# GpSimd's y sums in blocks of 512 columns, and another release of two x sums in the first image

## The chip, the cores and the metric

The kernel runs on one NeuronCore of one Trainium2 chip, in fp32 throughout. The metric is the device time of one execution in microseconds. Before the change it is 2624.86 us, the median of 3 runs (2623.23 to 2625.84).

## The reference

The inputs are 16 images `x` of 1024 channels by 32x32 = 1024 pixels, four weight matrices and a scale and a shift for each channel. For each image:

```
t = Wt x;  p = Wp x;  g = Wg x            # each 512x1024 times 1024x1024
att[o] = sum(a_o * p**o * g), o = 0..2    # three numbers over all of p and g
y = sum_o att[o] * a_o * t**o             # elementwise, 512x1024
z = Wz y                                  # 1024x512 times 512x1024
out = (z - mean(z)) / sqrt(var(z) + 1e-5) * gn_w + gn_b + x
```

## The kernel before, in words

**Two phases.** The first runs over all 16 images and gives p, g and from them `att`. The second runs over them again and gives t, y, z and the output. Every fp32 matmul is made of three (`three_pass`, L361 to L363): each operand is split into a high part, rounded to the matmul type, and a low part, the rest. ScalarE makes the high part (a CAST, as L539 for x in the first phase, L615 for x and L655 for y in the second), and VectorE the low part (a subtraction of two SBUF operands: L793, L919, L934). A matmul group starts when the low part is there.

**Sums in front of the products.** Both p, g and z are made of seven products of half matrices (`STAGES = 7`), whose right-hand operands are sums and differences of the four quarters of x or y. GpSimd makes these sums. In the first phase an image has four sums of four blocks of 128x512 (`b_sums`, L1196): R11, RT, R12 and RT again. In image 0 VectorE makes the first two itself and GpSimd only R12 (the third) and the second RT (the fourth). The third sum feeds the fourth product, the fourth sum the sixth. In image 0 VectorE also makes the weights' sums (L785) and their low parts (`a_split`, L780), between the splits of x, and the products' results are read from PSUM (L799, L811).

**The y sums.** In the second phase an image has four sums, each of both blocks at once, 128x1024 (`y_sums`, L1222): Y11 = Y12 - Y11, YT = Y22 - Y11, Y12 = Y22 - Y12, and after the split of the second product YT = Y21 - YT. The first waits for two blocks of Y12 from `u_to_w` (L927, counted by `w_ready`), the fourth for both low parts of the second product (`y_lo_ready`).

**The order on each engine in the second phase** is written out by hand, in `body`. For image b, PE does the second half of t (`t_group(b, 1)`), the first z product, the first half of t of the next image (`t_group(b + 1, 0)`, eight chunks of x, loaded and split in four pairs q = 0 to 3), and then the other six z products. While PE is in `t_group(b + 1, 0)`, VectorE does, in this order: `u_to_w` of Y12 and Y22 (L927 x4), the split of pair 1 (L919), of pair 2, one row of the last image's output (`scale`, L1018), the two low parts of the second z product (L934), the split of pair 3 (L919), the two of the third product, and three rows more. ScalarE does the matching casts, and between pair 2 and the second product's cast it finishes an output row (L675) and issues its DMA. GpSimd does the first three y sums at the start of this stretch and the fourth once the second product is split. The last image has no next t group: PE goes through the z products alone, and VectorE does output rows between their splits.

Semaphores count blocks. `z_order` gives the place of a product in the order of an image.

Of the kernel before, what the change touches and what calls it, by code (L numbers as in the profile page):

```python
# [17 lines left out]
SET = 4  # L18
# [9 lines left out]
STAGES = 7  # L28
KB = KX // 2
# [3 lines left out]
A_ORDER = (0, 1, 2, 3, 5, 4, 6)  # L33
AZ_ORDER = (0, 5, 1, 2, 6, 3, 4)
OPENS = (0, 1, 4)
KZ = KY // 2
# [5 lines left out]
def z_order(b):  # L42

    return (0, 2, 1, 3, 4, 5, 6) if isinstance(b, int) and b == NB - 1 else tuple(range(STAGES))
# [16 lines left out]
ALU = mybir.AluOpType  # L61
# [4 lines left out]
def rbf_nonlocal_block(nc, x, wt_t, wpg_t, wz, wz_t, gn_w, gn_b, out):  # L66
# [16 lines left out]
    with ctx:  # L83
# [49 lines left out]
        Y11, Y21 = [y_raw[:, 0:2, :], y_raw[:, 4:6, :]], [y_raw[:, 2:4, :], y_raw[:, 6:8, :]]  # L133
        Y12, Y22, YT = (y_raw[:, i:i + 2, :] for i in (8, 10, 12))
# [40 lines left out]
        a_lo_ready = sem("a_lo_ready")  # L175
# [334 lines left out]
        def _(act):  # L510
# [127 lines left out]
            def y_split(b, j, odd):  # L638

                at = z_order(b).index(j)  # L640
                for k in range(KZ):
                    if j in (0, 2):
                        act.wait_ge(w_ready, SET * 2 * b + j + k + 1)
                    elif j == 6:
                        act.wait_ge(w_ready, SET * (2 * b + 2))
                    else:
                        act.wait_ge(y_summed, 4 * b + {1: 2, 3: 3, 4: 1, 5: 4}[j])
                    if k == 0:

                        if isinstance(b, int) and STAGES * b + at < 2:  # L650
                            act.wait_ge(prod_done, SET * STAGES * NB)
                        else:
                            act.wait_ge(z_done, SET * (STAGES * b + at - 1))
                    slot = 2 * ((at + odd) % 2) + k
                    nc.scalar.copy(y_hi[:, slot, :], y_from(j, odd)[:, k, :]).then_inc(y_hi_ready, 1)  # L655
# [514 lines left out]
        @block.gpsimd  # L1170
        def _(pool):
            for j in range(3):
                nc.gpsimd.memset(alpha2[:, :, j:j + 1], ALPHA2[j])
            nc.gpsimd.memset(st[:, 4:5], 0.0)
            nc.gpsimd.memset(st[:, 7:8], -0.5)
            nc.gpsimd.memset(ones[:, :], 1.0).then_inc(consts_ready, 1)

            def channel_factors(b):

                pool.wait_ge(st_step, ST_STEPS * b + ST_STEPS)  # L1180
                if not (isinstance(b, int) and b == 0):
                    pool.wait_ge(fin_done, MZ * b)
                pool.sem_inc(pool_waited, 1)
                nc.gpsimd.tensor_tensor(st[:, 6:7], st[:, 5:6], st[:, 7:8], ALU.pow).then_inc(rstd_ready, 1)  # L1184
                pool.wait_ge(rstd_ready, b + 1)
                pool.sem_inc(pool_waited, 1)
                nc.gpsimd.tensor_scalar(scale_a[:, :], gnw[:, :], st[:, 6:7], 1.0, ALU.mult, ALU.mult)
                nc.gpsimd.tensor_scalar(shift_t[:, :], gnw[:, :], st[:, 6:7], st[:, 1:2],
                                        ALU.mult, ALU.mult).then_inc(shift_ready, 1)
                pool.wait_ge(shift_ready, b + 1)  # L1190
                pool.sem_inc(pool_waited, 1)
                nc.gpsimd.tensor_tensor(shift_b[:, :], shift_t[:, :], gnb[:, :], ALU.add).then_inc(ab_ready, 1)

            def b_sum(dst, in0, in1, k, op):
                d, i0, i1 = (flat_t[:, 4 * buf + k, :] for buf in (dst, in0, in1))
                nc.gpsimd.tensor_tensor(d, i0, i1, op).then_inc(b_summed, 1)  # L1196

            def b_sums(b):

                if isinstance(b, int):  # L1200
                    pool.wait_ge(b_lo_ready, KB * 3)
                else:
                    for k in range(KB):
                        pool.wait_ge(b_landed[R12], 16 * b + 16)
                        pool.wait_ge(b_lo_ready, KB * STAGES * b + k + 1)
                        b_sum(R11, R12, R11, k, ALU.subtract)
                        pool.wait_ge(b_landed[R22], 16 * b + 16)
                        pool.wait_ge(b_summed, 16 * b + 2 * k + 1)
                        b_sum(RT, R22, R11, k, ALU.subtract)
                for k in range(KB):  # L1210
                    pool.wait_ge(b_summed, 16 * b + 8)
                    b_sum(R12, R22, R12, k, ALU.subtract)
                for k in range(KB):
                    pool.wait_ge(b_landed[R21], 16 * b + 16)
                    pool.wait_ge(b_lo_ready, KB * (STAGES * b + 1) + k + 1)
                    b_sum(RT, R21, RT, k, ALU.subtract)

            b_sums(0)
            with pool.Fori(1, NB) as b:
                b_sums(b)  # L1220
            def y_sum(dst, in0, in1):
                nc.gpsimd.tensor_tensor(dst, in0, in1, ALU.subtract).then_inc(y_summed, 1)  # L1222

            def y_sums(b, odd):

                pool.wait_ge(w_ready, SET * (2 * b + 1) + 2)
                pool.wait_ge(y_lo_ready, KZ * STAGES * b + KZ)
                y_sum(Y11[odd], Y12, Y11[odd])
                pool.wait_ge(w_ready, SET * (2 * b + 2))
                pool.wait_ge(y_summed, 4 * b + 1)  # L1230
                y_sum(YT, Y22, Y11[odd])
                pool.wait_ge(y_summed, 4 * b + 2)
                y_sum(Y12, Y22, Y12)
                pool.wait_ge(y_lo_ready, KZ * (STAGES * b + z_order(b).index(1) + 1))
                y_sum(YT, Y21[odd], YT)

            y_sums(0, 0)
            pool.wait_ge(consts_ready, 1)
            pool.wait_ge(gn_landed, 32)
            channel_factors(0)  # L1240
            y_sums(1, 1)
            with pool.Fori(1, NB // 2 - 1) as c:
                channel_factors(2 * c - 1)
                y_sums(2 * c, 0)
                channel_factors(2 * c)
                y_sums(2 * c + 1, 1)
            channel_factors(LAST - 2)
            y_sums(LAST - 1, 0)
            channel_factors(LAST - 1)
            y_sums(LAST, 1)  # L1250

            pool.wait_ge(y_lo_ready, KZ * (STAGES * LAST + 4))
            for j in range(4, STAGES):
                for k in range(KZ):
                    slot = 2 * ((j + 1) % 2) + k
                    pool.wait_ge(y_hi_ready, KZ * (STAGES * LAST + j) + k + 1)
                    nc.gpsimd.tensor_tensor(y_lo[:, slot, :], (Y11[1], YT, Y22)[j - 4][:, k, :],
                                            y_hi[:, slot, :].bitcast(FP32), ALU.subtract).then_inc(y_lo_ready, 1)
            channel_factors(LAST)
# [31 lines left out]
```

## Time and profile before

| | |
|---|---|
| median of 3 runs | 2624.86 us |
| the profiled execution | 2623.92 us, span 2622.0 us |
| PE busy | 2553.6 us, 97% |
| VectorE busy | 1939.8 us, 74% |
| ScalarE busy | 877.4 us, 33% |
| GpSimd busy | 603.1 us, 23% |
| granted TensorE clock | 0.995 of full speed |
| end chain | PE 81%, DVE 10%, issue 4%, ACT 3% |

TensorE is the engine that is nearly always busy, so what counts is where it isn't. The profile names, for each wait of an engine, the instruction that ended it. The time outside the span of the profiled execution is 1.9 us.

### The profile page before, as it was taken

What the parts mean: (1) busy time and instruction counts of PE and PEld (TensorE: products, weight loads), DVE (VectorE), ACT (ScalarE), POOL (GpSimd) and SP (SyncE); (2) the same over time, 40 slices, a digit from 0 to 9 for tenths busy, and PEclk for the clock granted to TensorE, in tenths of its full rate; (3) what the DMA queues carried; (4) which work ended last, traced back from release to release, by engine and by line L of the source; (5) the groups of instructions that cost most, each with busy time, mean ns of one, the idle gap of its engine ahead of it and who ended that gap; (6) DMA issues with size and microseconds to landing.
All of it is one profiled execution on the core that took longest, in us unless ns stands there. A gap on an engine that the chain in (4) does not pass through costs nothing.

```text
span 2622.0 us, 34240 instructions
## 1 busy us (share of the span) xinstructions
PE 2553.6 (97%) x11202; PEld 2097.6 (80%) x11202; DVE 1939.8 (74%) x2807; ACT 877.4 (33%) x1295; POOL 603.1 (23%) x392
## 2 busy tenths in 40 slices
PE   7999999999999999999999999999999999999995
PEld 5888888888888888888888788887888878788884
DVE  8776667777666777766778777877778667777777
ACT  4222222222222222223433433344333433344333
POOL 2332234333223334321101111011101111011102
PEclk9999999999999999999999999999999999999998
DMA  4111111111111111112324543355334543345334
GB/s 161 49 49 65 65 48 64 48 48 48 64 64 48 64 48 48 48 64 88 115 102 145 193 154 131 118 177 181 125 129 146 193 147 132 125 177 178 128 145 161
DMA packets 111386, 280.57 MB, mean 107 GB/s; under 512 B 7840, under 2 KB 7840, under 8 KB 111264
## 3 DMA queue, kind: packets, MB, share of 16 engines
q1 hardware_dynamic: 93984, 216.04, 24.7%
q10 hardware_dynamic: 17280, 62.92, 6.1%
q8 instruction: 74, 1.21, 0.2%
q14 instruction: 48, 0.39, 0.1%
HBM read 211.82 MB, written 67.11 MB: 106 GB/s over the span
## 4 chain that ended last, share of the span: by engine, by line
PE 81%; DVE 10%; issue 4%; ACT 3%; ACTq 0%; DMA 0%; POOL 0%; DVEq 0%; SPq 0%; POOLq 0%
PE bank_a L361 14%; PE bank_a L363 14%; PE bank_a L362 14%; PE bank_b L361 13%; PE bank_b L363 13%; PE bank_b L362 13%; DVE x_lo L919 2%; DVE stats L969 2%; DVE flat_t L811 1%; ACT x_hi L615 1%; DVE split_b L793 1%; DVE z_sb L958 1%; DVE fin L1018 1%; ACT fin L675 1%; ACT y_hi L655 0%
## 5 line engine op out<-in xcount | busy, mean ns | idle before, releaser
L793 DVE TENSOR_TENSOR split_b<-flat_t,split_b 128x512 fp32r<-128x512 f32 x448 | 405.3, 912 | 336.9 <-ACT split_b L539 336.9
L1196 POOL TENSOR_TENSOR flat_t<-flat_t 128x512 f32<-128x512 f32 x248 | 405.4, 1656 | 783.8 <-DVE split_b L793 760.3
L539 ACT CAST split_b<-flat_t 128x512 fp32r<-128x512 f32 x448 | 279.8, 625 | 876.3 <-PE bank_a L363 430.8
L361 PE MATMUL bank_a<-split_b,split_a 128*128 128x512 f32 x768 | 301.3, 392 | 10.2 <-DVE split_b L793 6.9
L361 PE MATMUL bank_b<-split_b,split_a 128*128 128x512 f32 x768 | 300.4, 391 | 5.2 <-DVE split_a L780 3.5
L362 PE MATMUL bank_a<-split_b,split_a 128*128 128x512 f32 x768 | 300.4, 391 | 0.0
L363 PE MATMUL bank_a<-split_b,split_a 128*128 128x512 f32 x768 | 300.2, 391 | 0.0
L362 PE MATMUL bank_b<-split_b,split_a 128*128 128x512 f32 x768 | 298.9, 389 | 0.0
L363 PE MATMUL bank_b<-split_b,split_a 128*128 128x512 f32 x768 | 298.9, 389 | 0.0
L919 DVE TENSOR_TENSOR x_lo<-x_raw,x_hi 128x1024 fp32r<-128x1024 f32 x128 | 216.7, 1693 | 92.3 <-ACT x_hi L615 92.2
L1222 POOL TENSOR_TENSOR y_raw<-y_raw 128x1024 f32<-128x1024 f32 x64 | 167.9, 2623 | 365.9 <-DVE y_raw L927 268.6
L615 ACT CAST x_hi<-x_raw 128x1024 fp32r<-128x1024 f32 x128 | 135.1, 1056 | 343.6 <-PE bank_a L363 180.6
L811 DVE SCALAR_TENSOR_TENSOR flat_t<-flat_t 128x512 f32<-128x512 f32 x192 | 239.0, 1282 | 0.1
L655 ACT CAST y_hi<-y_raw 128x512 fp32r<-128x512 f32 x224 | 128.2, 621 | 265.7 <-PE bank_a L363 128.3
L361 PE MATMUL bank_b<-x_hi,w_hi 128*128 128x512 f32 x512 | 201.8, 394 | 11.6 <-DVE x_lo L919 11.5
L361 PE MATMUL bank_a<-x_hi,w_hi 128*128 128x512 f32 x512 | 201.5, 394 | 8.3 <-DVE x_lo L919 8.3
L675 ACT ACTIVATE fin<-fin,shift_b 128x1024 f32<-128x1024 f32 x120 | 138.6, 1155 | 190.0 <-DVE fin L1018 164.1
L1184 POOL TENSOR_TENSOR st<-st 128x1 f32<-128x1 f32 x16 | 8.9, 556 | 834.4 <-DVE st L993 834.4
L363 PE MATMUL bank_a<-x_hi,w_lo 128*128 128x512 f32 x512 | 199.6, 390 | 0.0
L363 PE MATMUL bank_b<-x_hi,w_lo 128*128 128x512 f32 x512 | 199.5, 390 | 0.0
L362 PE MATMUL bank_b<-x_lo,w_hi 128*128 128x512 f32 x512 | 199.4, 389 | 0.0
L362 PE MATMUL bank_a<-x_lo,w_hi 128*128 128x512 f32 x512 | 199.4, 389 | 0.0
(121 smaller groups left out, 4899.7 us busy)
## 6 DMA issues: line engine op xcount, KB each, us to landing
x_raw<-in_x_dram SPq DMA_DIRECT2D x132, 512.0 KB, 3.7
flat_t<-in_x_dram SPq DMA_DIRECT2D x61, 1024.0 KB, 4.9
fin<-in_x_dram SPq DMA_DIRECT2D x120, 512.0 KB, 5.2
out_dram<-fin ACTq DMA_DIRECT2D x116, 512.0 KB, 3.5
flat_t<-in_x_dram SPq DMA_DIRECT2D x4, 512.0 KB, 9.4
flat_t<-in_wpg_t_dram SPq DMA_DIRECT2D x4, 512.0 KB, 10.2
z_sb<-in_wt_t_dram SPq DMA_DIRECT2D x4, 512.0 KB, 5.2
z_sb<-in_wz_t_dram SPq DMA_DIRECT2D x4, 512.0 KB, 6.6
```

The costliest lines, as they stand in the source:

```text
L361: nc.tensor.matmul(bank, hi_w, hi_x, start=first, stop=False, skip_group_check=resumed)
L362: nc.tensor.matmul(bank, hi_w, lo_x, start=False, stop=False, skip_group_check=resumed)
L363: return nc.tensor.matmul(bank, lo_w, hi_x, start=False, stop=last, skip_group_check=resumed)
L539: nc.scalar.copy(b_hi[:, k, :], flat_t[:, 4 * B_FROM[j] + k, :]).then_inc(b_hi_ready, 1)
L615: nc.scalar.copy(x_hi[:, at:at + 2, :], x_raw[:, q % 2, :, :]).then_inc(x_hi_ready, 1)
L655: nc.scalar.copy(y_hi[:, slot, :], y_from(j, odd)[:, k, :]).then_inc(y_hi_ready, 1)
L675: nc.scalar.activation(row, row, ACT.Identity, bias=shift_b[:, m:m + 1]).then_inc(fin_done, 1)
L793: nc.vector.tensor_tensor(b_lo[:, k, :], flat_t[:, 4 * B_FROM[j] + k, :], b_hi[:, k, :].bitcast(FP32), ALU.subtract).then_inc(b_lo_ready, 1)
L811: nc.vector.scalar_tensor_tensor(out=tmp_b[:, n, :], in0=p_in, scalar=1.0, in1=g_in, op0=ALU.mult, op1=ALU.mult, accum_out=att_part[:, ord ...
L919: nc.vector.tensor_tensor(x_lo[:, at:at + 2, :], x_raw[:, q % 2, :, :], x_hi[:, at:at + 2, :].bitcast(FP32), ALU.subtract).then_inc(x_lo_r ...
L1196: nc.gpsimd.tensor_tensor(d, i0, i1, op).then_inc(b_summed, 1)
L1222: nc.gpsimd.tensor_tensor(dst, in0, in1, ALU.subtract).then_inc(y_summed, 1)
```

## The change

GpSimd's four y sums of 128x1024 become eight of 128x512. Each block waits for the blocks that it reads alone, and `y_summed` counts 8 for an image where it counted 4. ScalarE's cast of a block of y waits for that block's sum alone. In image 0 the third x sum is released by 9 low parts of x (the first of the third product) where it was 12 (all four), and its fourth x sum by 24 low parts of the weights as well, which are there once the `a_split` of a22 and of s1 are through (VectorE, in the loop's stage 3).

```
-                        act.wait_ge(y_summed, 4 * b + {1: 2, 3: 3, 4: 1, 5: 4}[j])
+                        act.wait_ge(y_summed, 8 * b + {1: 2, 3: 4, 4: 0, 5: 6}[j] + k + 1)
...
                 if isinstance(b, int):
-                    pool.wait_ge(b_lo_ready, KB * 3)
+                    pool.wait_ge(b_lo_ready, KB * 2 + 1)
...
+                if isinstance(b, int):
+                    pool.wait_ge(a_lo_ready, KB * A_ORDER.index(4) + KB)
                 for k in range(KB):
                     pool.wait_ge(b_landed[R21], 16 * b + 16)
...
-            def y_sum(dst, in0, in1):
-                nc.gpsimd.tensor_tensor(dst, in0, in1, ALU.subtract).then_inc(y_summed, 1)
+            def y_sum(dst, in0, in1, k):
+                nc.gpsimd.tensor_tensor(dst[:, k, :], in0[:, k, :], in1[:, k, :], ALU.subtract).then_inc(y_summed, 1)
...
-                pool.wait_ge(w_ready, SET * (2 * b + 1) + 2)
-                pool.wait_ge(y_lo_ready, KZ * STAGES * b + KZ)
-                y_sum(Y11[odd], Y12, Y11[odd])
-                pool.wait_ge(w_ready, SET * (2 * b + 2))
-                pool.wait_ge(y_summed, 4 * b + 1)
-                y_sum(YT, Y22, Y11[odd])
-                pool.wait_ge(y_summed, 4 * b + 2)
-                y_sum(Y12, Y22, Y12)
-                pool.wait_ge(y_lo_ready, KZ * (STAGES * b + z_order(b).index(1) + 1))
-                y_sum(YT, Y21[odd], YT)
+                for k in range(KZ):
+                    pool.wait_ge(w_ready, SET * (2 * b + 1) + k + 1)
+                    pool.wait_ge(y_lo_ready, KZ * STAGES * b + k + 1)
+                    y_sum(Y11[odd], Y12, Y11[odd], k)
+                for k in range(KZ):
+                    pool.wait_ge(w_ready, SET * (2 * b + 1) + KZ + k + 1)
+                    pool.wait_ge(y_summed, 8 * b + k + 1)
+                    y_sum(YT, Y22, Y11[odd], k)
+                for k in range(KZ):
+                    pool.wait_ge(y_summed, 8 * b + k + 1)
+                    y_sum(Y12, Y22, Y12, k)
+                for k in range(KZ):
+                    pool.wait_ge(y_lo_ready, KZ * (STAGES * b + z_order(b).index(1)) + k + 1)
+                    y_sum(YT, Y21[odd], YT, k)
```

The instructions of PE and VectorE stand as before. On GpSimd, at the y sums of an image (`y_raw` holds all quarters of y), before:

```order
L1222 TENSOR_TENSOR y_raw<-y_raw 128x1024 [waits y_lo_ready,w_ready]
L1222 TENSOR_TENSOR y_raw<-y_raw 128x1024 [waits y_summed,w_ready]
L1222 TENSOR_TENSOR y_raw<-y_raw 128x1024 [waits y_summed]
L1222 TENSOR_TENSOR y_raw<-y_raw 128x1024 [waits y_lo_ready]
L1184 TENSOR_TENSOR st<-st 128x1 [waits st_step,consts_ready,gn_landed]
```

and after the change:

```order
L1224 TENSOR_TENSOR y_raw<-y_raw 128x512 [waits y_lo_ready,w_ready] x2
L1224 TENSOR_TENSOR y_raw<-y_raw 128x512 [waits y_summed,w_ready] x2
L1224 TENSOR_TENSOR y_raw<-y_raw 128x512 [waits y_summed] x2
L1224 TENSOR_TENSOR y_raw<-y_raw 128x512 [waits y_lo_ready] x2
L1184 TENSOR_TENSOR st<-st 128x1 [waits st_step,consts_ready,gn_landed]
```

The same columns are covered by twice as many instructions, in the same order. On GpSimd in image 0 (`flat_t` holds the quarters of x), the change gives:

```order
L1176 MEMSET ones 128x128
L1196 ISA
L1196 TENSOR_TENSOR flat_t<-flat_t 128x512 [waits b_summed,b_lo_ready]
L1196 TENSOR_TENSOR flat_t<-flat_t 128x512 [waits b_summed] x3
L1196 TENSOR_TENSOR flat_t<-flat_t 128x512 [waits b_lo_ready,b_landed2,a_lo_ready]
L1196 TENSOR_TENSOR flat_t<-flat_t 128x512 [waits b_lo_ready,b_landed2] x3
```

The first block of the fourth sum has got the wait on the weights' low parts; nothing has changed its place.

## Rows read from the trace of the kernel before

**Rows 1.** Waits of PE over the span: released by, us, times, longest us.

```profile
PE bank_b L361 <- DVE x_lo L919: 11.5, 8, 1.8
PE bank_a L404 <- DVE mean_var L978: 10.1, 6, 6.4
PE bank_a L361 <- DVE x_lo L919: 8.3, 7, 1.5
...
PE bank_a L361 <- DVE flat_t L811: 3.2, 1, 3.2
PE bank_b L361 <- DVE z_sb L958: 2.5, 1, 2.5
PE bank_a L361 <- DVE y_lo L934: 1.4, 1, 1.4
```

**Rows 2.** L361 from 1390 to 2500 us: idle time before it, times.

```profile
  DVE x_lo L919: 18.9, 14
```

**Rows 3.** Timeline of VectorE, 1628 to 1650 us: start, length, and idle before.

```profile
1628.44 2.71 DVE L927 TENSOR_TENSOR y_raw<-bank_b,y_raw 128x512 f32<-128x512 f32 x4 [3.89 <-ACT y_raw L632]
1631.40 2.08 DVE L919 TENSOR_TENSOR x_lo<-x_raw,x_hi 128x1024 fp32r<-128x1024 f32 x1 [0.25 <-ACT x_hi L615]
1636.52 2.77 DVE L919 TENSOR_TENSOR x_lo<-x_raw,x_hi 128x1024 fp32r<-128x1024 f32 x1 [3.04 <-ACT x_hi L615]
1639.22 1.27 DVE L1018 SCALAR_TENSOR_TENSOR fin<-z_sb,scale_a,fin 128x1024 f32<-128x1024 f32 x1
1643.04 1.29 DVE L934 TENSOR_TENSOR y_lo<-y_raw,y_hi 128x512 fp32r<-128x512 f32 x2 [2.55 <-ACT y_hi L655]
1644.51 3.37 DVE L919 TENSOR_TENSOR x_lo<-x_raw,x_hi 128x1024 fp32r<-128x1024 f32 x1 [0.18 <-ACT x_hi L615]
```

**Rows 4.** Timeline of GpSimd, the same stretch.

```profile
1629.98 8.24 POOL L1222 TENSOR_TENSOR y_raw<-y_raw 128x1024 f32<-128x1024 f32 x3 [11.56 <-DVE y_raw L927]
1644.41 2.39 POOL L1222 TENSOR_TENSOR y_raw<-y_raw 128x1024 f32<-128x1024 f32 x1 [6.19 <-DVE y_lo L934]
```

**Rows 5.** Timeline of PE, 1645.4 to 1648.6 us.

```profile
1645.66 0.39 PE L362 MATMUL bank_b<-x_lo,w_hi 128*128 128x512 f32 x1
1645.89 0.39 PE L363 MATMUL bank_b<-x_hi,w_lo 128*128 128x512 f32 x1
1647.93 0.50 PE L361 MATMUL bank_b<-x_hi,w_hi 128*128 128x512 f32 x1 [1.66 <-DVE x_lo L919]
1648.27 0.40 PE L362 MATMUL bank_b<-x_lo,w_hi 128*128 128x512 f32 x1
```

**Rows 6.** Timeline of ScalarE, 1639 to 1646 us.

```profile
1642.38 1.14 ACT L655 CAST y_hi<-y_raw 128x512 fp32r<-128x512 f32 x2 [0.70 <-ACT fin L675]
1643.43 1.05 ACT L615 CAST x_hi<-x_raw 128x1024 fp32r<-128x1024 f32 x1
```

**Rows 7.** L919 over the span: count, ns min/median/max, first and last start.

```profile
L919 DVE TENSOR_TENSOR x_lo<-x_raw,x_hi x128: 1215/1224/3385, 1238.1 to 2540.8; 128x1024 fp32r<-128x1024 f32 x128
```

**Rows 8.** Timeline of VectorE in image 0.

```profile
39.00 2.49 DVE L785 TENSOR_TENSOR sums_b<-flat_t,sums_b 128x512 f32<-128x512 f32 x4
41.41 2.49 DVE L780 TENSOR_TENSOR split_a<-sums_a,split_a 128x512 fp32r<-128x512 f32 x4
...
51.84 5.78 DVE L780 TENSOR_TENSOR split_a<-flat_t,split_a 128x512 fp32r<-128x512 f32 x4
57.55 2.48 DVE L780 TENSOR_TENSOR split_a<-sums_a,split_a 128x512 fp32r<-128x512 f32 x4
```

**Rows 9.** Timeline of GpSimd, windows 39:45, 51.4:56.3 and 2573:2575.5.

```profile
39.16 5.89 POOL L1196 TENSOR_TENSOR flat_t<-flat_t 128x512 f32<-128x512 f32 x1 [38.04 <-DVE split_b L793]
...
51.33 5.15 POOL L1196 TENSOR_TENSOR flat_t<-flat_t 128x512 f32<-128x512 f32 x3
...
2573.44 2.52 POOL L1257 TENSOR_TENSOR y_lo<-y_raw,y_hi 128x512 fp32r<-128x512 f32 x2 [5.07 <-ACT y_hi L655]
```

**Rows 10.** PE in image 0, and its next z product after 1655 us.

```profile
46.95 0.47 PE L361 MATMUL bank_b<-split_b,split_a 128*128 128x512 f32 x1 [0.22 <-issue]
...
63.21 0.47 PE L361 MATMUL bank_a<-split_b,split_a 128*128 128x512 f32 x1 [3.17 <-DVE flat_t L811]
...
1658.99 0.39 PE L361 MATMUL bank_b<-y_hi,wz_split 128*128 128x512 f32 x1
```

**Rows 11.** VectorE, window 1656:1659: the u of the next image read out.

```profile
1656.71 2.70 DVE L927 TENSOR_TENSOR y_raw<-bank_b,y_raw 128x512 f32<-128x512 f32 x4 [4.04 <-ACT y_raw L632]
```

## The prediction

> **What bounds the kernel.** I read the busy shares first: PE is busy 97% of the span, so only its waits can be won. The list of PE's waits [rows 1] is next. The largest entry is one kind: matmuls of t wait for L919, VectorE's low part of a pair of x chunks, 19.8 us in 15 waits. mean_var's 10.1 us is mostly one wait of 6.4 at the very end, behind the last image's statistics, which no sum touches. Between 1390 and 2500 us there are 14 waits for L919, 18.9 us [rows 2], so about 1.35 us for each image.
>
> The timelines of one such image show where they come from. The split of pair 3 starts at 1644.51 and takes 3.37 us [rows 3], where the same instruction takes 1.22 in the median [rows 7]. At 1644.41 GpSimd had begun the fourth y sum, 2.39 us long [rows 4]. The split ends at 1647.88, 1.08 after the sum: it stood still until the sum was over and then did its work. PE's next matmul starts at 1647.93, after 1.66 us idle [rows 5]. The second operand pair of the split lies in SBUF, like the sum's. L927, with one operand from PSUM, keeps its pace beside the sums (2.71 us for four, [rows 3], while the first sum runs from 1629.98 [rows 4]). So: a VectorE instruction with two SBUF operands and a GpSimd sum take turns, and a turn is a whole instruction. What a turn costs VectorE: 3.37 - 1.22 = 2.15 us for a sum of 1024 columns; for one of 512, four splits took 5.78 us beside GpSimd and 2.48 alone [rows 8], of which three were held up: 3.30 / 3 = 1.10 us.
>
> **The y sums as blocks, steady part.** Eight sums of 512 for four of 1024. Alone, two blocks take 2.52 us [rows 9] against 2.39 for one sum [rows 4], 0.13 more on an engine that is idle 77% of the span, and its waits are for others: nothing. What changes is the turn in front of pair 3. The fourth sum's first block is released by the first low part of the second product, done at 1643.04 + 0.69 = 1643.73. It gets its turn when the second low part ends (1644.33) and ends some 1.15 later, at 1645.5. The split of pair 3, waiting since 1644.51, is next, and ends 1.08 later, at 1646.56, in place of 1647.88. The second block goes after it, in front of the third product's low parts; PE wants these two products later.
>
> PE could have started at 1645.89 + 0.23 = 1646.12 (0.23 is the step between matmuls in [rows 5]). What it loses now is 1.81 from start to start, and 0.11 and some hundredths in the slower steps right after (0.34 for 0.23): a listed wait of 1.66 costs 1.92 to 1.96. So 14 waits of 18.9 us cost 18.9 + 14 x 0.26 = 22.5 us. Of that 0.44 plus a restart of 0.1 would stay with a split that ends at 1646.56. But the split itself comes earlier. Its chain is: third sum over, pair 2 split (ends 1639.29), output row, row finished, cast of y (1642.38), cast of pair 3 (1643.43) [rows 3, 6]. With blocks the first sum starts one L927 earlier (2.71 / 4 = 0.67), and pair 2 has only the last block of the third sum before it: 0.4 to 1.6 us earlier. The images alternate between a wait of about 1.65 and one of about 1.3, and the shorter ones go wholly. I leave 0.3 in half of the images, 2 us together: **20.5 us gained**. Bounds: 22.5 (all), and 22.5 - 14 x 0.54 = 15.
>
> Behind the wait, PE comes 1.9 us earlier to the second next z product (1658.99 [rows 10]), which needs the bank that L927 clears, the first at 1656.71 + 0.69 = 1657.40 [rows 11]: 1.6 us of slack. The rows in front of L927 (ScalarE's finishing of three output rows) come some 0.6 earlier too. I count no new wait, and make it a rival.
>
> **Last image.** PE waits 1.4, 0.9 and 2.5 us there; VectorE is the one that is late, with splits and output rows between turns. The turns take as long in sum; only the first comes 0.67 us earlier, and the first split waits for half a sum. **0.7 us gained**, between 0 and 1.4 (the first wait, [rows 1]).
>
> **Image 0.** Two edits that act on one stretch. GpSimd's very first sum took 5.89 us, from 39.16 to 45.05 [rows 9]. During it eight VectorE instructions with two SBUF operands ran at full pace (2.49 us for four, twice, [rows 8]), though at 51.33 both engines wait in turn (5.15 for three sums beside the 5.78 for four splits, [rows 8, 9]). Two readings. (a) The first sum has 4.6 us (5.89 less 1.29, half of 2.52 and a little) in which it isn't reading yet: then a release at 35.5 (the first low part of the third product) gives a first block at 41.4 rather than 45.05, and GpSimd's four turns now fall on VectorE's weight sums and splits from 40.2 on, 4 x 1.10 = 4.4 us. VectorE reaches L799 at 48.2 in place of 43.81, and the fourth product starts at 49.6, 2.65 later than 46.95 [rows 10]. (b) VectorE's unbroken row of instructions kept GpSimd out; then the earlier release moves nothing.
>
> The Trainium skill, GPSIMD Engine Reference, section Instruction dispatch, says that the first call to a freshly loaded GpSimd kernel pays an instruction load of about 6 us that no instruction of the profile shows. The row of 5.89 fits that in kind; it makes (a) the likelier to me, and by its figure the first block would be ready at 42.8 and the rest of (a) the same.
>
> The fourth sum goes behind the two weight splits: 8 splits then take 4.96 where they took 8.26 (5.78 + 2.48): 3.3 us earlier to L811, for which PE waited 3.17 at 63.21 [rows 8, 10]. Against that its turns now fall on the four L793 between the L811. In (a): L793 done at 53.1, weight splits at 57.9, third L811 with two part turns at 62.1, the fourth needed 0.25 after. PE starts at 62.15 for 63.21 and waits 0.25 once: 0.8 gained. In (b): weight splits at 56.7, PE at 61.0 and limited by the fourth L811: 2.2 gained. If each L793 waits a whole turn, the fourth L811 comes at 65.4, 0.9 lost. **0.8 us gained**, between 2.2 and -0.9. The load of the next R21, which waits for the fourth sum, is issued some 8 us later, at 65, for a split at about 140: covered.
>
> **Sum.** 20.5 + 0.7 + 0.8 = 22.0 us off the profiled execution's 2623.92: 2601.9. The median of the runs is 0.9 higher: **2603 us**. Its own bounds: 22.5 + 1.4 + 2.2 = 26.1 gained, 2598.8; 15 + 0 - 0.9 = 14.1 gained, 2610.8.
>
> **Rivals.**
> *Both blocks go first.* The second block is released at 1644.33, as the whole sum is now, 0.1 us before the split of pair 3 starts. If its place is counted from its release, VectorE is held for both, and only the earlier chain is left: some 0.5 us for each of 14 images, 7 us, with 1.5 for the rest: 2616.4. Against it: at 51.33 GpSimd's three sums were all released long before, and VectorE still got a turn after each [rows 8, 9]. The Trainium skill, SBUF, section Who interferes with whom, says that issue order decides who blocks and that the one issued first has the pair for the whole instruction. Read with the block's release as its issue, that is this rival; read with its start, it is my forecast.
> *The bank clearing takes the wait's place.* L927 has 1.6 us of slack against the 1.9 that PE gains. If ScalarE's rows come no earlier (they wait for a DMA issue each), 0.3 to 0.4 is lost in each image and the new wait restarts PE at a price of 0.1 to 0.2: 22.5 becomes 17.5, 2606.
> *Nothing but image 0 moves.* The split of pair 3 is as late as now, since the order of turns sets it elsewhere: 2623 to 2625. The timeline speaks against it, since the split ends 1.08 after the sum.
> *Slower.* If a turn of a small sum isn't 1.10 but the whole contended length, 5.15 / 3 = 1.72, and VectorE waits two of them before pair 3, it is held 3.4 in place of 2.15: 1.2 us more in each of 14 images, 2624.9 + 17 = 2642. It decides from two turns in front that are longer than 1.08 each, what they are now together. The 1.10 of [rows 8] includes all waiting, and so speaks against it.
>
> **How the numbers follow.** Forecast 0.65, bank clearing 0.12, both blocks first 0.14, nothing 0.05, slower 0.04. A measurement of this kernel can tell about 0.2%, 5.2 us, from no change. The first three are faster by more than that: 0.91; nothing is 0.05, slower 0.04. The range goes from 2598, the forecast's best, to 2617, which takes in the third case.
>
> **What would show it.** After the change: waits of PE for L919 between 1390 and 2500 us of 0 to 4 us rather than 18.9, L919's longest near 2.3 us rather than 3.39, sums of about 1.3 us and 1.7 where contended. In image 0: the first sum starting at 35.5 and still near 5.9 long, the eight weight splits at 0.6 each, PE's wait for L811 mostly gone but a wait of 2 to 3 us before the fourth product; if (b), the first sum ends at 45.05 still. I am wrong if L919 of pair 3 stays at 3.4 us, or if PE shows a new wait for L927 of over 1 us.

## The result, and the profile after

The changed kernel takes 2598.31 us, the median of 4 runs (2597.78 to 2598.48), against 2624.05 us for the kernel before (4 runs, 2622.76 to 2625.84): a ratio of 0.9901, with a 95% interval of 0.9884 to 0.9918. That is 25.7 us less; on another chip it was 24.0 less (experiment 8). The forecast was 2603, with a range of 2598 to 2617, so the result lies 0.3 us inside the range's lower end.

The list of PE's waits after the change (released by; us, times, longest):

```profile
PE bank_a L404 <- DVE mean_var L978: 9.7, 6, 6.4
PE bank_a L361 <- DVE split_b L793: 6.9, 2, 5.6
PE bank_b L361 <- DVE split_a L780: 3.9, 4, 1.1
PE bank_b L361 <- DVE z_sb L958: 3.5, 1, 3.5
PE bank_b L361 <- DVE split_b L793: 2.6, 1, 2.6
PE bank_b L361 <- DVE x_lo L919: 1.0, 1, 1.0
PE bank_a L361 <- DVE y_lo L934: 0.9, 1, 0.9
```

The two entries for L919 have become one wait of 1.0 us, which lies at 1276.7, ahead of the first y sum; the 14 waits of [rows 2] are gone. What mean_var costs is nearly as it was (10.1 before). New is 2.6 us for L793, in image 0, and L811 is no longer there. In the last image the wait of 1.4 for L934 is gone, and the one for L958 has grown from 2.5 to 3.5.

VectorE's timeline in the image that answers to [rows 3]:

```profile
1622.16 2.70 DVE L927 TENSOR_TENSOR y_raw<-bank_b,y_raw 128x512 f32<-128x512 f32 x4 [3.88 <-ACT y_raw L632]
1625.10 1.55 DVE L919 TENSOR_TENSOR x_lo<-x_raw,x_hi 128x1024 fp32r<-128x1024 f32 x1 [0.24 <-ACT x_hi L615]
1630.24 1.22 DVE L919 TENSOR_TENSOR x_lo<-x_raw,x_hi 128x1024 fp32r<-128x1024 f32 x1 [3.58 <-ACT x_hi L615]
1631.38 2.31 DVE L1018 SCALAR_TENSOR_TENSOR fin<-z_sb,scale_a,fin 128x1024 f32<-128x1024 f32 x1
1636.23 1.29 DVE L934 TENSOR_TENSOR y_lo<-y_raw,y_hi 128x512 fp32r<-128x512 f32 x2 [2.54 <-ACT y_hi L655]
1637.71 2.06 DVE L919 TENSOR_TENSOR x_lo<-x_raw,x_hi 128x1024 fp32r<-128x1024 f32 x1 [0.18 <-ACT x_hi L615]
1639.70 2.38 DVE L934 TENSOR_TENSOR y_lo<-y_raw,y_hi 128x512 fp32r<-128x512 f32 x2
```

GpSimd's timeline in the same stretch, to be held against [rows 4] (the last line is the first block of the pair above it, by itself), and PE's, against [rows 5]:

```profile
1623.02 9.59 POOL L1224 TENSOR_TENSOR y_raw<-y_raw 128x512 f32<-128x512 f32 x6 [10.88 <-DVE y_raw L927]
1637.01 3.92 POOL L1224 TENSOR_TENSOR y_raw<-y_raw 128x512 f32<-128x512 f32 x2 [4.39 <-DVE y_lo L934]
...
1637.01 1.68 POOL L1224 TENSOR_TENSOR y_raw<-y_raw 128x512 f32<-128x512 f32 x1 [4.39 <-DVE y_lo L934]
```

```profile
1639.61 0.39 PE L363 MATMUL bank_b<-x_hi,w_lo 128*128 128x512 f32 x1
1639.84 0.49 PE L361 MATMUL bank_b<-x_hi,w_hi 128*128 128x512 f32 x1
1640.16 0.39 PE L362 MATMUL bank_b<-x_lo,w_hi 128*128 128x512 f32 x1
```

Pair 3's split (1637.71) takes 2.06 us where it took 3.37. It stands still for what is left of the first block, which ends at 1638.69, and does its work between the two, 1.08 us later; the price has moved to the L934 behind it, 2.38 us for two instead of 1.29, which nobody waits for. PE goes from 1639.61 to 1639.84 without a gap. It is a close thing: the split ends at 1639.77.

**Where the time went.** I compared when PE starts its n-th matmul in the two traces. The shift, after less before, at places named by the time before:

```
at us        36     47     65     75   1390   2495   2580    end
shift us  +0.34  +2.99  -0.84  -1.89  -2.18 -24.42 -25.04 -25.55
```

The 0.34 at the start is the landing of the first loads (the start-up, in what follows); it goes from -0.7 to 0.5 over all the runs below. So image 0 gave 2.2 us, the steady part of the second phase (1390 to 2495 us) 22.2 and the last image 0.6; 0.3 came in small steps over the first phase and 0.5 behind the last matmul.

The kernel before was traced once, and three of the experiments (6, 7 and 11) leave its second phase as it is, so their shifts show how far a trace moves by itself:

- Over the first phase they shift by -0.3 to -0.4 us too, so that 0.3 isn't the change's.
- Over the steady part they shift by -0.8, +0.9 and -0.5, so a figure of that part is good to about 0.9 us.
- In the last image they shift by -1.6 to -1.7. Their granted clock there is 1.00 from 2570 to 2580 us, where the trace of the kernel before has 0.83. The 0.6 of the change holds only between traces with the same clock: the changed kernel, experiment 8 and experiment 9 all give 0.6, at 0.93 from 2540 to 2566. Experiment 10, at 1.00, gives 2.2, again 0.6 more than the three. Experiments 1, 2 and 12, at 0.87, lose 0.3 to 0.6.
- Behind the start of the last matmul all four traces with the old y sums take 17.7 to 17.8 us, and all ten with blocks among them 17.2. So the 0.5 goes with the change; why, I don't know.

### The profile page after: what moved, and what is told of

Its sections match the earlier page's. It is cut to its first block, busy times and chain, and to the rows that moved or that the text cites. A ratio compares the mean times of both kernels' runs of the same rounds, so it can differ in the third digit from the quotient of the medians.

```text
span 2596.5 us, 34330 instructions
## 1 busy us (share of the span) xinstructions
PE 2550.0 (98%) x11202; PEld 2098.6 (81%) x11202; DVE 1920.3 (74%) x2807; ACT 876.1 (34%) x1295; POOL 639.4 (25%) x456
## 4 chain that ended last, share of the span: by engine, by line
PE 90%; DVE 6%; issue 1%; ACT 1%; DVEq 0%; POOL 0%; ACTq 0%; POOLq 0%
PE bank_a L361 15%; PE bank_a L363 15%; PE bank_a L362 15%; PE bank_b L361 15%; PE bank_b L363 15%; PE bank_b L362 15%; DVE stats L969 2%; DVE z_sb L958 1%; DVE flat_t L811 0%; DVE y_lo L934 0%; DVE split_b L793 0%; DVE x_raw L1018 0%; DVE y_raw L1018 0%; DVE y_raw L927 0%; DVE fin L1018 0%
## 5 line engine op out<-in xcount | busy, mean ns | idle before, releaser
L793 DVE TENSOR_TENSOR split_b<-flat_t,split_b 128x512 fp32r<-128x512 f32 x448 | 407.5, 917 | 333.9 <-ACT split_b L539 333.9
L1196 POOL TENSOR_TENSOR flat_t<-flat_t 128x512 f32<-128x512 f32 x248 | 404.8, 1655 | 782.3 <-DVE split_b L793 741.1
L361 PE MATMUL bank_a<-split_b,split_a 128*128 128x512 f32 x768 | 301.0, 392 | 7.1 <-DVE split_b L793 6.9
L361 PE MATMUL bank_b<-split_b,split_a 128*128 128x512 f32 x768 | 300.8, 392 | 6.5 <-DVE split_a L780 3.9
L1224 POOL TENSOR_TENSOR y_raw<-y_raw 128x512 f32<-128x512 f32 x128 | 204.8, 1631 | 334.8 <-DVE y_raw L927 257.2
L919 DVE TENSOR_TENSOR x_lo<-x_raw,x_hi 128x1024 fp32r<-128x1024 f32 x128 | 178.7, 1396 | 100.9 <-ACT x_hi L615 100.8
L811 DVE SCALAR_TENSOR_TENSOR flat_t<-flat_t 128x512 f32<-128x512 f32 x192 | 238.9, 1281 | 0.1
L361 PE MATMUL bank_b<-x_hi,w_hi 128*128 128x512 f32 x512 | 201.6, 394 | 1.1 <-DVE x_lo L919 1.0
L934 DVE TENSOR_TENSOR y_lo<-y_raw,y_hi 128x512 fp32r<-128x512 f32 x218 | 164.6, 773 | 49.1 <-ACT y_hi L655 49.1
L361 PE MATMUL bank_a<-x_hi,w_hi 128*128 128x512 f32 x512 | 200.7, 392 | 0.0
```

The costliest lines, as they stand in the source:

```text
L361: nc.tensor.matmul(bank, hi_w, hi_x, start=first, stop=False, skip_group_check=resumed)
L793: nc.vector.tensor_tensor(b_lo[:, k, :], flat_t[:, 4 * B_FROM[j] + k, :], b_hi[:, k, :].bitcast(FP32), ALU.subtract).then_inc(b_lo_ready, 1)
L811: nc.vector.scalar_tensor_tensor(out=tmp_b[:, n, :], in0=p_in, scalar=1.0, in1=g_in, op0=ALU.mult, op1=ALU.mult, accum_out=att_part[:, ord ...
L919: nc.vector.tensor_tensor(x_lo[:, at:at + 2, :], x_raw[:, q % 2, :, :], x_hi[:, at:at + 2, :].bitcast(FP32), ALU.subtract).then_inc(x_lo_r ...
L934: nc.vector.tensor_tensor(y_lo[:, slot, :], raw[:, k, :], y_hi[:, slot, :].bitcast(FP32), ALU.subtract).then_inc(y_lo_ready, 1)
L1224: nc.gpsimd.tensor_tensor(dst[:, k, :], in0[:, k, :], in1[:, k, :], ALU.subtract).then_inc(y_summed, 1)
```

## The experiments

All are compared with the kernel before on the same chip, whose median there is given each time. Shifts of PE are against the trace of the kernel before, as above. Image 0's gain is the shift at 75 us less that at 36. Where an experiment was executed once, its time has no interval and only its trace is used.

**1. The y blocks alone.**

```
-                    pool.wait_ge(b_lo_ready, KB * 2 + 1)
+                    pool.wait_ge(b_lo_ready, KB * 3)
...
-                if isinstance(b, int):
-                    pool.wait_ge(a_lo_ready, KB * A_ORDER.index(4) + KB)
```

> The changed kernel with image 0's releases as they were before: only the y sums are in blocks. The trace after the change has PE 2.2 us earlier out of image 0 and 22.2 us earlier over the steady part. If the two parts add up: 2600.5 us, and PE shows no wait for L919 after 1390 us. If the y blocks alone need image 0's head start (they should not): 2605 or more. If image 0's releases are what PE lost on rather than gained by: under 2598.

2600.45 us against 2622.23 (ratio 0.9917, 0.9900 to 0.9933). PE shifts by 22.4 us between 1390 and 2495 and by nothing in image 0, with no wait for L919 from 1388 to 2495 us. The parts add up.

**2. Without the earlier third x sum.**

```
-                    pool.wait_ge(b_lo_ready, KB * 2 + 1)
+                    pool.wait_ge(b_lo_ready, KB * 3)
```

> The changed kernel with the third x sum of image 0 released at 12 low parts again; only the fourth x sum's new wait stays. Theory: the earlier third sum costs VectorE its four turns in front of the fourth product (PE's wait of 2.57 us at 49.94 and the half clock behind it), and all of image 0's gain comes from the weight splits that run at full pace. Then the fourth product starts near 46.95 as before, the weight splits end near 56.7, PE waits at most 1 us for L811 and its clock stays whole: 1.5 to 2 us less than the changed kernel, 2596.5. Rival: the two releases only work together, since the first sum takes 5.9 us when it is released at 39.16: 2598 to 2600.

2596.81 us against 2622.23 (0.9903, 0.9886 to 0.9919). In its trace the fourth product of image 0 starts as early as before and the fifth waits 0.60 us for L811 in place of 3.17 [rows 10]:

```profile
47.20 0.47 PE L361 MATMUL bank_b<-split_b,split_a 128*128 128x512 f32 x1 [0.21 <-issue]
60.87 0.47 PE L361 MATMUL bank_a<-split_b,split_a 128*128 128x512 f32 x1 [0.60 <-DVE flat_t L811]
```

Image 0 gives 3.9 us: 2.6 is the earlier start of the fifth product, and 1.3 is won behind it, where the granted clock stays at 1.00 and was 0.50 in the kernel before. The earlier third sum is the half of the change that costs.

**3. The first three y sums in blocks, the fourth whole.**

```
+            def y_whole(dst, in0, in1):
+                nc.gpsimd.tensor_tensor(dst, in0, in1, ALU.subtract).then_inc(y_summed, 2)
...
-                for k in range(KZ):
-                    pool.wait_ge(y_lo_ready, KZ * (STAGES * b + z_order(b).index(1)) + k + 1)
-                    y_sum(YT, Y21[odd], YT, k)
+                pool.wait_ge(y_lo_ready, KZ * (STAGES * b + z_order(b).index(1) + 1))
+                y_whole(YT, Y21[odd], YT)
```

> The changed kernel with the fourth y sum whole again (128x1024, released by both low parts); the first three stay in blocks. Theory of turns, as predicted (the turn in front of pair 3 is the gain, the chain gives 0.4 to 0.5 us an image): L919's longest stays at 3.4 us, PE keeps about 1 us in each image: 2611. Rival: the chain of casts and splits in front of pair 3 comes 1.5 us earlier (it does in the trace after the change, 9.3 us from the first L927 to the end of pair 2's split, where it was 10.9), and that alone hides the turn of 2.15: PE waits 0 to 0.3 us, 2599 to 2601.

2614.51 us against 2622.23 (0.9971, 0.9961 to 0.9982). VectorE's timeline has the long split again, and L361's idle time from 1388 to 2495 us is mostly back:

```profile
1640.64 3.45 DVE L919 TENSOR_TENSOR x_lo<-x_raw,x_hi 128x1024 fp32r<-128x1024 f32 x1 [0.18 <-ACT x_hi L615]
...
  DVE x_lo L919: 13.4, 12
```

PE gains 6.2 us in the steady part, 0.44 an image. The theory of turns holds. Its number, 2611, was 3.5 too low: I had put what an image keeps at 1 us, and the 12 waits cost 16 us together (22.2 less 6.2), 1.1 each as listed and the rest in the slow steps behind each wait. That is 2 of the 3.5; the rest I can't place. The rival mistook what it saw: pair 2's split does end 1.5 us earlier, but the output row behind it (L1018) now stands in the last block's turn (2.31 us above, 1.27 in [rows 3]) and gives 1.0 back.

**4. The fourth y sum in blocks, the first three whole** (`y_whole` as in experiment 3).

```
...
-                for k in range(KZ):
-                    pool.wait_ge(w_ready, SET * (2 * b + 1) + k + 1)
-                    pool.wait_ge(y_lo_ready, KZ * STAGES * b + k + 1)
-                    y_sum(Y11[odd], Y12, Y11[odd], k)
...
+                pool.wait_ge(w_ready, SET * (2 * b + 1) + 2)
+                pool.wait_ge(y_lo_ready, KZ * STAGES * b + KZ)
+                y_whole(Y11[odd], Y12, Y11[odd])
...
```

> The changed kernel with the first three y sums whole again and the fourth in blocks. Theory of turns: pair 3's split ends 1.3 us earlier than in the kernel before; it is 0.4 us late in every second image and in time in the others: 2602 to 2604. Rival, that the chain is the cause: pair 3's split stands where it stood, 2615 to 2620.

2604.13 us against 2622.23 (0.9933, 0.9917 to 0.9950). VectorE, PE, and L361's idle time from 1388 to 2495 us:

```profile
1638.83 2.05 DVE L919 TENSOR_TENSOR x_lo<-x_raw,x_hi 128x1024 fp32r<-128x1024 f32 x1 [0.18 <-ACT x_hi L615]
...
1640.94 0.50 PE L361 MATMUL bank_b<-x_hi,w_hi 128*128 128x512 f32 x1 [0.44 <-DVE x_lo L919]
...
  DVE x_lo L919: 3.0, 7
```

The split is short, and PE waits 0.44 us in every second image, as worked out. The steady part gives 17.1 us. With experiment 3's 6.2 that is 23.3, for 22.2 of both at once, which is as near as such figures are good: the turn in front of pair 3 is about three quarters of the gain, the chain the rest. Whether the chain gains by the earlier release of the first three sums or by their shorter turns wasn't tried apart.

**5. The third x sum early, the fourth right behind it** (one execution).

```
-                if isinstance(b, int):
-                    pool.wait_ge(a_lo_ready, KB * A_ORDER.index(4) + KB)
```

> The changed kernel without the fourth x sum's new wait in image 0: GpSimd makes eight x sums in a row from 35.9 us. Theory: each takes a turn of 1.10 us from VectorE; from 35.9 to 49.5 us VectorE loses eight turns in front of L799, so the fourth product starts 4.4 us later than the changed kernel's 49.94, at 54; the weight splits then run alone. PE leaves image 0 2 to 3 us later than in the changed kernel: 2600.5 to 2601.5. Rival: VectorE has room and only the order changes: 2598 to 2599.

2604.63 us against 2624.24. PE, and a line of busy times behind its wait. Such a line has the stretch and its length, the busy time of PE, its weight loads, VectorE, ScalarE and GpSimd, each with the number of instructions, and then the granted clock (PEclk), DMA share and GB/s:

```profile
54.19 0.77 PE L361 MATMUL bank_b<-split_b,split_a 128*128 128x512 f32 x1 [6.24 <-DVE split_b L793]
...
54.20:59.60 5.40, 5.40 (x13) 4.24 (x14) 5.40 (x10) 0.00 (x0) 0.00 (x0) 0.50 0.06 4
```

The fourth product starts where eight turns put it. But image 0 now loses 2.6 us against the kernel before, 4.8 against the changed kernel, where I had said 2 to 3: the fourth product starts 4.6 us later than in the changed kernel (start-up taken off), and until 80 us PE has no further wait in which that could be made up. PE is at 1.2 GHz (PEclk 0.50) all through the stretch shown.

**6. A small GpSimd tensor_tensor ahead of the first x sum** (one execution). On the kernel before (PE's first use of `ones` then waits for `ones_ready`):

```
...
+            pool.wait_ge(consts_ready, 1)
+            nc.gpsimd.tensor_tensor(ones[:, 0:64], ones[:, 0:64], ones[:, 64:128], ALU.mult).then_inc(ones_ready, 1)
```

> The kernel before with one small extra GpSimd tensor_tensor (128x64 of ones times ones) at the very start, so that the first x sum at 39 us is no longer the first instruction of its kind. If the 5.89 us of that sum is a cost of first use: the sum takes 1.3 to 1.8 us, VectorE's four weight sums and four splits from 39.0 on take 4.4 us longer together, and the fourth product starts 2 to 3 us later. If GpSimd is kept out by VectorE's row of instructions: the sum takes 5.9 us again and ends at 45.05, and nothing moves (2624).

2622.53 us against 2624.24. GpSimd:

```profile
1.21 0.32 POOL L1179 TENSOR_TENSOR ones<-ones 128x64 f32<-128x64 f32 x1
39.30 5.89 POOL L1199 TENSOR_TENSOR flat_t<-flat_t 128x512 f32<-128x512 f32 x1 [37.77 <-DVE split_b L794]
```

The extra instruction takes 0.32 us and the first sum 5.89 all the same. First use of such an instruction isn't the cause.

**7. The third x sum released by 11 low parts** (one execution). On the kernel before:

```
-                    pool.wait_ge(b_lo_ready, KB * 3)
+                    pool.wait_ge(b_lo_ready, KB * 3 - 1)
```

> The kernel before with the third x sum of image 0 released by 11 low parts rather than 12, so some 1.2 us earlier, at 38 us, between L793 and L780. If what keeps GpSimd out is the row of four L785, which wait for nothing: the first sum now takes a turn before it (1.7 us), and the next ones either go on in turn or are the ones kept out. If any VectorE instruction that is ready ahead of time keeps it out: the first sum lasts from 38 to 45.05, 7.1 us. In both cases the time is within 1.5 us of 2624.

2624.37 us against 2624.24. GpSimd's first sum, then VectorE:

```profile
37.28 1.68 POOL L1196 TENSOR_TENSOR flat_t<-flat_t 128x512 f32<-128x512 f32 x1 [36.15 <-DVE split_b L793]
...
39.43 6.89 DVE L785 TENSOR_TENSOR sums_b<-flat_t,sums_b 128x512 f32<-128x512 f32 x4
```

Released two VectorE instructions earlier, the same first sum gets its turn, and the four L785, which let nobody in before, alternate with the next sums. The time of one execution says little here: in the trace the fourth product starts 7.2 us late and image 0 loses 2.2 us, and 1.6 come back in the last image, where the clock is whole.

**8 and 9. The changed kernel and experiment 2's kernel side by side on one chip.**

> The changed kernel once more, on the same chip and in the same rounds as the next one: 25 to 26 us under the kernel before.

> The changed kernel with the third x sum of image 0 released at 12 low parts, as in the second experiment, now beside the changed kernel. In the trace of that one PE left image 0 3.9 us earlier than in the kernel before, and 2.2 us earlier in the changed kernel's. If that holds: 1.7 us less than the changed kernel, in every pair of medians. If the difference of the traces was one execution's luck with the clock: within 0.5 us of the changed kernel.

The kernel before takes 2621.43 us here (7 runs), the changed one 2597.40 (2597.13 to 2597.78; 0.9906, 0.9890 to 0.9923), and the one without the earlier third sum 2596.72 (2595.66 to 2597.66; 0.9904, 0.9887 to 0.9920). In the traces image 0 gives 2.2 and 3.9 us, the same as the first time for each. The medians are 0.7 apart and the runs overlap: the 1.7 us in image 0 is shown by the traces, that it shortens the whole by as much isn't (0.6 of it is given back in the steady part of these two traces, whose code there is the same).

In experiment 8 the clock stayed whole behind the wait of 2.58 us at 49.7, and PE left image 0 at the same place, 2.2 us ahead: it then waited 0.6 us at 62.4, which it did not do when the clock had been cut.

**10. The fourth y sum's first block released as late as the whole sum was.** On the changed kernel:

```
-                    pool.wait_ge(y_lo_ready, KZ * (STAGES * b + z_order(b).index(1)) + k + 1)
+                    pool.wait_ge(y_lo_ready, KZ * (STAGES * b + z_order(b).index(1)) + KZ)
```

> The changed kernel, but the first block of the fourth y sum waits for both low parts of the second product, as the whole sum did. It is then released some 0.1 us before pair 3's split starts. Theory of turns (the split, once waiting, goes between the two blocks): pair 3's split takes 2.1 to 2.3 us and ends at most 0.2 us later than in the changed kernel: within 1 us of it. Rival, both blocks go first: the split takes 3.4 us again and PE waits 1.0 to 1.3 us in each image: 2612 to 2616.

2598.68 us against 2621.43 (0.9915, 0.9898 to 0.9931), 1.3 above experiment 8, where I had said within 1. The steady part gives 21.1 us in its trace, and 21.7 to 22.9 in the seven traces with the changed kernel's y sums. VectorE:

```profile
1638.07 2.27 DVE L919 TENSOR_TENSOR x_lo<-x_raw,x_hi 128x1024 fp32r<-128x1024 f32 x1 [0.18 <-ACT x_hi L615]
1640.27 1.77 DVE L934 TENSOR_TENSOR y_lo<-y_raw,y_hi 128x512 fp32r<-128x512 f32 x1
```

The split goes between the blocks also when both are released before it starts. Both blocks first is refuted; the length of one turn is what matters, and the earlier release of this block is worth about 1 us at most.

**11. Waits in VectorE's row** (one execution). On the kernel before, in front of each of the four L785:

```
+                            dve.wait_ge(p1_copied, k + 1)
```

> The kernel before with a wait in front of each of the four L785 of image 0 on a semaphore of ScalarE that has long been reached, so that no VectorE instruction in the row of eight is without a wait. If it is the lack of waits in that row that keeps GpSimd's first sum out: the sum takes 1.3 to 1.8 us, the three next ones take turns, and the fourth product starts 2 to 3 us later, with PE's clock cut behind that wait. If not: 5.9 us again, ending near 45.05.

2622.72 us against 2621.43.

```profile
39.29 5.88 POOL L1197 TENSOR_TENSOR flat_t<-flat_t 128x512 f32<-128x512 f32 x1 [38.16 <-DVE split_b L793]
```

Instructions without a wait are not what keeps GpSimd out.

**12. One block of the third x sum early, three at the old place.** On the changed kernel:

```
                 for k in range(KB):
+                    if isinstance(b, int) and k == 1:
+                        pool.wait_ge(b_lo_ready, KB * 3)
                     pool.wait_ge(b_summed, 16 * b + 8)
```

> The changed kernel, but in image 0 only the first block of the third x sum is released at 9 low parts, the other three at 12. If GpSimd is kept out by the row of four L785 and four L780 whenever a sum starts inside it: block 0 runs from 35.9 to 37.6 and costs VectorE one turn of 1.10; block 1 starts inside the row, lasts over 4 us and ends near 46.2; the fourth product starts at 46.6 without the waits of 0.2, 0.6 and 0.7 us, and PE leaves image 0 0.5 to 1.5 us earlier than in the ninth experiment: 24.5 to 27 us under the kernel before on this chip. If what was kept out was only GpSimd's first x sum, whatever runs beside it: block 0 is short, and block 1 takes its turn too, 1.7 us, so VectorE loses four turns again, the fourth product starts 2 to 3 us late, and the time is that of the changed kernel.

2598.07 us against 2621.57 (0.9908, 0.9895 to 0.9922). GpSimd, then VectorE:

```profile
35.54 1.68 POOL L1196 TENSOR_TENSOR flat_t<-flat_t 128x512 f32<-128x512 f32 x1 [34.41 <-DVE split_b L793]
40.26 5.08 POOL L1196 TENSOR_TENSOR flat_t<-flat_t 128x512 f32<-128x512 f32 x3 [3.03 <-DVE split_b L793]
...
40.10 5.78 DVE L785 TENSOR_TENSOR sums_b<-flat_t,sums_b 128x512 f32<-128x512 f32 x4
```

Block 1 starts 0.16 us into the first L785, as the first sum of the kernel before does, and gets its turn behind it: the three blocks take 5.08 us together. So a row of such instructions doesn't keep out every sum that starts in it. Image 0 gives 2.2 us, as in the changed kernel: the second branch of the expectation.

## Why the prediction was right, point by point

*The number.* 4.7 us too high. The profiled execution gained 25.4 us where the sum had 22.0: 1.7 of the difference is the steady part, 1.4 image 0 and 0.5 the end behind the last matmul, which the sum lacked; the start-up and other small terms take a little back. Another 1.1 is the step from the profiled execution to the median, put at +0.9 and measured at -0.2. That the result fell inside the range owes something to luck: experiment 8, the same kernel, took 2597.40 on a chip where the kernel before was faster too.

*What bounds it, and the y blocks.* Right, and by the mechanism stated. VectorE's subtractions of two SBUF operands and GpSimd's sums take turns, and a turn is one instruction. A turn costs VectorE 2.15 us for 1024 columns and 1.10 for 512. The split of 3.45 us in experiment 3 fits, and so does the one of 2.06 here: 0.98 was left of the first block, and it ended 1.08 later. Experiment 3 gives the whole turn back and most of the wait with it, experiment 4 takes the turn away and all but 3.0 us of the waits. The Trainium skill, SBUF, section Who interferes with whom, states that a VectorE instruction with two SBUF inputs contends with a GpSimd one that reads SBUF; that the first to issue holds the shared pair for the whole instruction it says of VectorE's two-port modes. The traces show the whole instruction for these subtractions too. On who is next they say more than the page: a VectorE instruction that has begun to wait goes ahead of GpSimd's next one, even if that was released earlier (experiment 10).

*The size.* The steady part was put at 20.5 us and gave 22.2, good to about 0.9. The term that was off is the 2 us left in every second image: there the turn and the earlier chain together end the split just in time (17.6 us from the first L927, where PE needs it at 17.7). Each alone fell out as worked out: 0.44 us of wait with the turn alone, 0.44 us an image for the chain alone. That a listed wait costs 0.26 more than it says came true too: 14 waits of 18.9 us gave back 22.2, 0.24 each more than listed.

*Bank clearing.* The slack of 1.6 us was enough; no wait for L927 appeared. The rival's price was worked out too low by its own terms: 0.3 to 0.4 us and a restart of 0.1 to 0.2 in each of 14 images make 22.5 into 14 to 17, not 17.5.

*Last image.* Put at 0.7, measured 0.6 between traces with the same granted clock there. The clock, which this term left out, moves that stretch by more than the change does.

*Image 0.* Put at 0.8, measured 2.2. That this is the upper bound of the prediction is chance, since the bound was worked out for reading (b), which did not come about. Two steps failed. The first is reading (a), that the first sum needs 4.6 us before it reads. After the change it takes 1.68:

```profile
35.89 1.68 POOL L1196 TENSOR_TENSOR flat_t<-flat_t 128x512 f32<-128x512 f32 x1 [34.76 <-DVE split_b L793]
```

So the four turns came at once and fell on the splits of the third product, not on the weight sums. As they are still four turns in front of L799, the start of the fourth product was forecast rightly (2.65 us late with the start-up taken off), and that of the fifth nearly: 0.9 us earlier for 0.8 (-0.58 at 63.21 us, and 0.34 of start-up). The wrong reading did not touch the number. The Trainium skill, GPSIMD Engine Reference, section Instruction dispatch, gives about 6 us for a first call to a freshly loaded kernel; no run here shows that for these sums, and experiment 6 speaks against it (0.32 us for the program's first such instruction). I let that section of the Trainium skill raise the chance of the wrong reading. Reading (b) as I put it falls as well: the earlier release did move the sums, and rows of ready VectorE instructions kept GpSimd out in one place only.

The second is the clock, which the sum left out. In the kernel before PE ran at 1.2 GHz behind its wait of 3.17 us at 63.21 (granted clock, column PEclk):

```profile
64.20:67.60 3.40, 3.40 (x9) 2.63 (x8) 3.40 (x8) 0.00 (x0) 0.00 (x0) 0.50 0.40 89
```

In the trace after the change the wait had moved to the fourth product, 2.57 us, and the cut with it:

```profile
49.94 0.47 PE L361 MATMUL bank_b<-split_b,split_a 128*128 128x512 f32 x1 [2.57 <-DVE split_b L793]
...
50.50:53.90 3.40, 3.40 (x10) 2.66 (x9) 3.40 (x6) 1.75 (x4) 0.00 (x0) 0.50 0.00 0
62.50:66.00 3.50, 3.50 (x15) 2.51 (x15) 3.50 (x6) 0.63 (x2) 2.23 (x2) 1.00 0.02 5
```

There it costs nothing, since PE would have had to wait for L811 at 62.4 anyway (experiment 8, without the cut, comes out at the same place). Before, nothing behind it absorbed it: the shift grows from -0.58 at the fifth product's start (63.21) to -1.89 at 68 us, where the stretch at 0.50 is over, and stays there. Those 1.3 us are the clock's part, and with the 0.9 above they make the 2.2. The direction of the two edits was only half seen: the later fourth sum gives 3.9 us, the earlier third takes 1.7 back (experiments 2 and 9).

Both figures are taken against one trace of the kernel before, and its clock isn't the same each time. Here are the lines of busy times from 63 to 69 us in that trace and in experiment 6's, whose wait for L811 is the same:

```profile
63.00:69.00 6.00, 5.79 (x19) 4.63 (x20) 5.36 (x12) 0.62 (x1) 0.00 (x0) 0.72 0.63 202
...
63.00:69.00 6.00, 5.65 (x13) 4.46 (x14) 5.03 (x11) 0.10 (x1) 0.00 (x0) 0.50 0.64 207
```

The stretch at 0.50 is longer there and in experiment 11, and PE leaves image 0 another 1.2 to 1.3 us later; against those two the change gives 3.5 us. In the six traces with the early third sum (in experiment 12 one block of it) and the late fourth, PE leaves image 0 at the same place, 2.2 us ahead, whether the clock was cut behind the fourth product (the changed kernel, experiment 3) or not (4, 8, 10 and 12).

*What stays open.* Why the first x sum takes 5.9 us when it is released at 12 low parts. It did so in all five kernels with that release (the one before, and experiments 1, 2 with 9, 6 and 11; 5.88 to 5.89 us), and not when released at 9 or 11. It isn't first use (6), nor instructions without waits (11), nor the row as such (12). That GpSimd had been idle for 34 to 38 us before its first sum is common to all cases, short ones too. I did not find what differs.

## What to carry to other kernels

When two engines take turns by whole instructions, the engine with slack should work in small pieces: the total held is the same, but the piece in front of the one instruction that the bottleneck waits for is short. Look in the timeline for an instruction that takes twice its median with the other engine's one ending just before its own work; releasing that work earlier mattered little beside it here (experiment 10), and an earlier release can cost if it puts the turns in front of the critical chain (experiments 2 and 5). Splitting a change into its parts pays even where it wins: here one of three edits worked against the other two. And before a gain of 1 or 2 us is credited to an edit, look at what the same stretch does in traces where the edit changes nothing: here it moved by up to 0.9 us, and by more where the clock differed.

## What the runs showed of the hardware that was not expected

- The first x sum of 5.9 us, in one exact place of the program, and 1.68 us when it is released 2 us earlier. In the kernel before it ends at 45.05, 1.15 us after the last of VectorE's eight two-operand instructions (43.90), so it was kept out until they were through.
- The clock behind nearly the same wait isn't always cut: behind 2.57 us at 49.9 PE ran at a granted clock of 0.50 in one execution of the changed kernel, and at 1.00 behind 2.58 us in another (experiment 8). Of the six traces with a wait of 2.5 to 2.9 us there, two have the cut. The line of experiment 8:

```profile
49.90:54.00 4.10, 3.74 (x15) 2.44 (x15) 4.10 (x8) 2.08 (x4) 0.00 (x0) 1.00 0.00 0
```

- A wait of PE for VectorE costs more than its listed length, also where the clock isn't cut. This the prediction had read from [rows 5] as 0.26 us; the 14 waits together gave 0.24 each.
